# The first image row's PV products among the next pair's scores, in banded attention on one core

**Profile.** One profiled execution on the slowest core, in us unless ns is written; L12 is line 12 of the kernel. 1 busy time (PEld: TensorE's weight loads), 2 busy tenths in 40 slices (PEclk: granted clock), 3 DMA queues, 4 the chain that ended last, 5 costly groups with the idle time before them and its releaser, 6 DMA issues.

```text
span 1994.6 us, 100450 instructions
## 1 busy us (share of the span) xinstructions
PE 1947.4 (98%) x43220; PEld 1678.3 (84%) x43220; DVE 1671.6 (84%) x2502; ACT 1077.1 (54%) x2836; POOL 775.2 (39%) x514
## 2 busy tenths in 40 slices
PE   7888999999999999999999999999999999999998
PEld 7767888888888888888888888888888888888887
DVE  8979898989898998988888877878787878778775
ACT  0044555565656565555656565555656565655553
POOL 0033443444444444434344443434344444444340
PEclk9989999999999999999999999999999999999999
DMA  9968666667666766655554555555555555555542
GB/s 391 354 172 246 180 183 191 186 170 199 181 188 170 197 181 181 179 151 148 141 157 133 156 140 153 146 148 152 139 160 139 156 138 156 139 155 144 150 128 86
DMA packets 551720, 342.19 MB, mean 172 GB/s; under 512 B 284304, under 2 KB 547344, under 8 KB 547600
## 3 DMA queue, kind: packets, MB, share of 16 engines
q1 hardware_dynamic: 551696, 341.93, 61.6%
HBM read 203.43 MB, written 67.11 MB: 136 GB/s over the span
## 4 chain that ended last, share of the span: by engine, by line
PE 90%; DVE 4%; DMA 3%; issue 2%; ACT 1%; SPq 0%; POOL 0%; DVEq 0%; ACTq 0%; POOLq 0%
PE ring L435 78%; PE ps_o L435 11%; DMA stat_x<-in_x 3%; PE ring L446 1%; DVE nat_moments L780 1%; DVE res L944 0%; DVE prob L957 0%; DVE x_turn L911 0%; DVE total L952 0%; DVE probT L962 0%; DVE moments L773 0%; DVE oT L936 0%; ACT ps_o L664 0%; DMA res<-in_x 0%; DMA out<-res 0%
## 5 line engine op out<-in xcount | busy, mean ns | idle before, releaser
L435 PE MATMUL ring<-xT,w_hi 128*128 128x512 f32 x3088 | 980.5, 399 | 3.0 <-POOLq L768 2.2
L435 PEld LDWEIGHTS ring<-xT,w_hi 128*128 128x128 f32 x3088 | 563.1, 189 | 126.0 <-POOLq L768 2.4
L664 ACT ACTIVATE ps_o<-score,peak 128x64 f32<-128x64 f32 x2048 | 508.9, 306 | 190.5 <-DVE oT L936 184.8
L435 PE MATMUL ring<-xT,w_lo 128*128 128x512 f32 x1544 | 608.5, 394 | 0.0
L671 ACT ACTIVATE oT<-ps_o 128x1024 fp32r<-128x1024 f32 x128 | 131.5, 1027 | 612.4 <-PE ps_o L435 612.4
L729 POOL TENSOR_TENSOR res<-res,b_out 128x1024 f32<-128x1024 f32 x128 | 308.4, 2410 | 372.2 <-DMA res<-in_x 372.2
L742 POOL CAST xT<-x_turn 128x1024 fp32r<-128x1024 f32 x127 | 132.1, 1040 | 685.4 <-PE ring L435 672.2
L435 PE MATMUL ring<-wo_hi,oT 128*128 128x256 f32 x2064 | 386.6, 280 | 2.4 <-DVE oT L936 2.4
L435 PEld LDWEIGHTS ring<-xT,w_lo 128*128 128x128 f32 x1544 | 290.7, 188 | 67.0
L435 PEld LDWEIGHTS ring<-wo_hi,oT 128*128 128x128 f32 x2064 | 325.3, 189 | 8.1 <-DVE oT L936 2.6
L944 DVE TENSOR_TENSOR res<-ring,res 128x1024 f32<-128x1024 f32 x128 | 156.7, 1224 | 180.9 <-PE ring L435 180.6
(11 more groups left out here) (85 smaller groups left out, 1893.4 us busy)
## 6 DMA issues: line engine op xcount, KB each, us to landing
xr<-in_x SPq DMA_DIRECT2D x512, 128.0 KB, 3.2
res<-in_x SPq DMA_DIRECT2D x128, 512.0 KB, 4.0
out<-res SPq DMA_DIRECT2D x128, 512.0 KB, 3.4
k_swap<-k_sb SPq DMA_DIRECT2D x256, 144.0 KB, 2.4
stat_x<-in_x SPq DMA_DIRECT2D x32, 1024.0 KB, 7.3
nat_x<-in_x SPq DMA_DIRECT2D x32, 1024.0 KB, 6.1
q_swap<-q_sb SPq DMA_DIRECT2D x256, 128.0 KB, 2.3
w_in<-in_w_in_t SPq DMA_DIRECT2D x1, 768.0 KB, 8.3
```

Of the source, the lines that this page charges most:

```text
L435: return pe.matmul(o, l, r, start=start, stop=stop)
L664: last = act.activation(exps[:, n // BB, n % BB], score[:, n], ACT.Exp, bias=peak[:, n:n + 1], scale=-1.0)
```

**Old kernel.**

| what | value |
|---|---|
| time, median of 3 runs | 1995.39 us (1991.81 to 1995.92) |
| profiled execution: its own time | 1996.36 us |
| profiled execution: span | 1994.6 us |
| granted TensorE clock, mean | 0.992 of full |
| TensorE matmul busy | 1947.4 us (98%) |
| TensorE weight load busy | 1678.3 us (84%) |
| VectorE busy | 1671.6 us (84%) |
| ScalarE busy | 1077.1 us (54%) |
| GpSimd busy | 775.2 us (39%) |

**Task.**

```python
g = v.reshape(B_, H_, W_, G, C_ // G)               # G = 32 groups
m = jnp.mean(g, axis=(1, 2, 4), keepdims=True)
s = jnp.var(g, axis=(1, 2, 4), keepdims=True)
gn = ((g - m) / jnp.sqrt(s + eps)).reshape(v.shape)
...
qkv = x2 @ w_in.T + b_in
q, k, v = (heads(q), heads(k), heads(v))
scores = jnp.einsum('bhid,bhjd->bhij', q, k) / jnp.sqrt(jnp.asarray(D, x.dtype))
keep = jnp.abs(i - j) <= band                       # band = 16
scores = jnp.where(keep, scores, -jnp.inf)
attn = jax.nn.softmax(scores, axis=-1)
out = jnp.einsum('bhij,bhjd->bhid', attn, v)
y = out @ w_out.T + b_out
...
x = x + y
```

**Patch.** PV is cut by image rows. The first row's products of pair t-1 stand among the scores of pair t: after each group of eight score products, four PV products of one block of keys, and the ninth block behind the last group; the second row's follow as a stage of their own. The waits ahead of the scores now include those for the first half of the probabilities and for the wrapped x of t+1; three waits ahead of PV become one, with a count worked out at the step's start. Each row has two adjacent banks of ps_o, and the two readers of ps_o (high and low part) follow that order. A pad ahead of wo_hi and wo_lo grows from 16 to 112 elements of each partition, which puts them at 192 modulo 512 bytes.

```diff
@@ -165,7 +165,7 @@
         q_swap = sb("q_swap", [P, KH, HB, QB])
         k_swap = sb("k_swap", [P, KH, WINDOW])
 
-        sb("half", [P, LINE])
+        sb("apart", [P, 7 * LINE])
         wo_hi = sb("wo_hi", [P, TOGETHER, KH, C], F32R)
         wo_lo = sb("wo_lo", [P, TOGETHER, KH, C], F32R)
 
@@ -305,6 +305,9 @@
         def at_step(t, n):
             return t.turn is None and t.fixed == n
 
+        def of_rows():
+            return ps_o[:].rearrange("p (s k) n -> p s k n", k=KH)[:, :, :, 0:SEQ]
+
         def stand_alone(eng, idle, pair):
 
             if pair.turn is not None:
@@ -494,8 +497,8 @@
 
             def project_q(pair):
                 weights_split(pair, 1)
-                pe.wait_ge(x_wrapped, pair.counts())
                 if at_step(pair, 0):
+                    pe.wait_ge(x_wrapped, 1)
                     pe.wait_ge(stat_taken, 4 * CHUNKS)
                 else:
 
@@ -534,13 +537,18 @@
                 assert n * 2 == size
                 return ap.rearrange("p (a b) -> p a b", b=n)[:, ::-(RING // n - 1)]
 
-            def scores(pair):
-                pe.wait_ge(k_kept, pair.counts(KH))
+            def scores_beside_v(pair, first_turned):
+
+
                 pe.wait_ge(swapped, pair.counts(SWAPS * 16))
 
                 pe.wait_ge(y_kept, (pair - 2 + NONE_Y).counts())
+
+                pe.wait_ge(x_wrapped, (pair + 1).counts())
+                pe.wait_ge(p_turned, first_turned)
                 stand_alone(pe, pe_idle, pair)
                 at = pair.slot(2)
+                keys = key_blocks()
 
                 for n in range(HB):
                     for s, (q, k) in enumerate(((q_swap, k_swap), (q_sb, k_sb))):
@@ -550,27 +558,35 @@
                             blk = HB * s + n
                             o = ring[QB * h:QB * (h + 1), KH * at + s].rearrange("p (n k) -> p n k", k=KB)
                             last = mm(o[:, n], q[lanes, h // 2, blk], window(k[lanes, h // 2], QB * blk, KB))
-                last.then_inc(s_done, 1)
-
-            def weigh_v(pair):
-                pe.wait_ge(p_turned, pair.counts(2) + NONE_P)
-                pe.wait_ge(v_turned, (pair + NONE_V).counts())
-
-                pe.wait_ge(olo_made, (pair - 1 + NONE_O).counts())
+                    if n == HB - 1:
+                        last.then_inc(s_done, 1)
+                    weigh_block(pair - 1, 0, keys[n])
+                weigh_block(pair - 1, 0, keys[HB])
+
+            def key_blocks():
+
+
+                return list(range(0, HB + 1, 2)) + list(range(1, HB, 2))
+
+            def weigh_block(pair, s, m):
+                first, end = max(m - 1, 0), min(m + 1, HB)
+                for h in range(HEADS):
+                    c = h % 2 if s else 1 - h % 2
+                    p0 = KB * (HB * s + m) - QB * (m > 0)
+                    lanes = slice(QB * h, QB * (h + 1))
+                    last = mm(ps_o[D * c:D * (c + 1), KH * s + h // 2, QB * first:QB * end],
+                              v_sb[lanes, pair.slot(2), (HB * s + m) % NB], probT[lanes, p0:p0 + QB * (end - first)],
+                              start=m == 0, stop=m == HB - 1)
+                return last
+
+            def weigh_v(pair, turned, rows=(1,)):
+                pe.wait_ge(p_turned, turned)
+
+
                 stand_alone(pe, pe_idle, pair)
-                at = pair.slot(2)
-
-
-                for m in list(range(0, HB + 1, 2)) + list(range(1, HB, 2)):
-                    first, end = max(m - 1, 0), min(m + 1, HB)
-                    for s in range(TOGETHER):
-                        for h in range(HEADS):
-                            c = h % 2 if s else 1 - h % 2
-                            p0 = KB * (HB * s + m) - QB * (m > 0)
-                            lanes = slice(QB * h, QB * (h + 1))
-                            last = mm(ps_o[D * c:D * (c + 1), TOGETHER * (h // 2) + s, QB * first:QB * end],
-                                      v_sb[lanes, at, (HB * s + m) % NB], probT[lanes, p0:p0 + QB * (end - first)],
-                                      start=m == 0, stop=m == HB - 1)
+                for m in key_blocks():
+                    for s in rows:
+                        last = weigh_block(pair, s, m)
                 last.then_inc(o_done, 1)
 
             def project_out(pair):
@@ -599,10 +615,14 @@
             pe.wait_ge(fin_dve, DEVIATIONS[0] + 3)
             pe.wait_ge(unused_cleared, 3)
 
+            pe.wait_ge(olo_made, NONE_O)
+
             def step(t):
+
+                turned = pe.snap((t - 1).counts(2) + NONE_P)
                 project_v(t)
-                scores(t)
-                weigh_v(t - 1)
+                scores_beside_v(t, (t - 1).over(1) * 2 + 1 + NONE_P)
+                weigh_v(t - 1, turned)
                 project_q(t + 1)
                 project_k(t + 1)
                 project_out(t - 1)
@@ -611,7 +631,7 @@
             with pe.Fori(0, PAIRS // BODY) as turn:
                 for k in range(BODY):
                     step(Pair(k, turn))
-            weigh_v(Pair(PAIRS - 1))
+            weigh_v(Pair(PAIRS - 1), 2 * PAIRS + NONE_P, (0, 1))
             project_out(Pair(PAIRS - 1))
 
         @block.scalar
@@ -668,7 +688,7 @@
             def o_high(pair):
                 act.wait_ge(o_done, (pair + UNUSED).counts())
                 act.wait_ge(y_done, (pair - 1 + UNUSED).counts())
-                act.activation(oT[:, 0].rearrange("p k (s q) -> p (k s) q", q=SEQ), ps_o[:, :, 0:SEQ],
+                act.activation(oT[:, 0].rearrange("p k (s q) -> p s k q", q=SEQ), of_rows(),
                                ACT.Identity).then_inc(ohi_made, 1)
 
             act.wait_ge(first_in, 16 * FIRST)
@@ -933,8 +953,8 @@
 
             def o_low(pair):
                 dve.wait_ge(ohi_made, pair.counts())
-                dve.tensor_tensor(oT[:, 1].rearrange("p k (s q) -> p (k s) q", q=SEQ), ps_o[:, :, 0:SEQ],
-                                  oT[:, 0].bitcast(F32).rearrange("p k (s q) -> p (k s) q", q=SEQ), ALU.subtract
+                dve.tensor_tensor(oT[:, 1].rearrange("p k (s q) -> p s k q", q=SEQ), of_rows(),
+                                  oT[:, 0].bitcast(F32).rearrange("p k (s q) -> p s k q", q=SEQ), ALU.subtract
                                   ).then_inc(olo_made, 1)
 
             def keep_y(pair):
```

**Forecast.** TensorE was taken to bound the kernel, with scores and PV staying at 3.1 us a pair. Fewer waits giving back 13 to 19 us, against 6 to 13 us for four-tile PV, made about 5 us faster: 1990 us, range 1960 to 2038.

**After the run.** The kernel now needs 14.3% more time.

The changed kernel took 2276.49 us (2274.08 to 2282.24, 4 runs) against 1993.6 us before in the same comparison: ratio 1.1431, 95% interval 1.1407 to 1.1454. It is 282.9 us slower, 2.21 us for each of the 128 pairs.

The account below looks back on a forecast made before the run.

Parts of the forecast that it names:

- That TensorE bounds the kernel, and that an earlier PV relieves no wait worth having: Whole kernel: TensorE busy 98% of the span; its wait for the second half of the probabilities cost 2.3 us in 1,400.
- By 11.4 ns each the two stages stay at 3.1 us: Scores and PV of each pair: the 272 matmul instructions stay as they are, so their time on TensorE does too.
- The strongest way to the other side: Scores and PV: 16 switches a pair may drain, 0.32 us a pair, 41 us, giving about 2035 us; slower overall 0.38.
- Fewer waits between short products give back 13 to 19 us: Between scores and PV, and at the next projection's first two matmuls: 0.1 to 0.15 us a pair given back.
- The second row's PV, on four of eight tiles, costs 0.05 to 0.1 us more a pair, at most 0.36: Second row's PV stage: 72 instructions cost at most 1.2 us against 0.84, likely 6 to 13 us more in all.
- Nothing counted for the shifted wo_hi and wo_lo: Output projection's factors, moved by the larger pad: no gain or loss was put into the forecast.

**Why the prediction was wrong.**

The forecast was 1990 us, with 1960 to 2038 as range, and the kernel took 2276.5 us against 1993.6 before. The main cause of the loss: each change between scores (tiles of 64 rows by 32 columns) and PV (the probabilities' product with v, tiles of 32 by 64) holds TensorE for about 0.15 us, in which no matmul starts, and the new order has 15 such changes in each of 128 pairs where there was one. With the first row's PV moved behind the scores in one piece, all else kept, the kernel took 2040.6 us: 236 us of the 283 were those fourteen changes. With 7 changes a pair in place of 15 it took 2117.0 us, 0.156 us for each one taken away. (The 236 us come to 0.13 us each, as an unbroken stretch of 128 scores runs 0.3 us a pair slower than four of 32.)

- **That TensorE bounds the kernel, and that an earlier PV relieves no wait worth having**: right. TensorE has 93% of the chain after, and there was nothing to win on the other side, since its wait for the second half of the probabilities had cost 2.3 us in 1,400 before.
- **"By 11.4 ns each the two stages stay at 3.1 us"**, for the 272 matmul instructions of scores and PV: this step failed, and it is the one that lost the forecast. The mean of instructions that follow their like was carried over to an order in which they do not. The two stages took 5.38 us a pair. Within a round the spacing is even shorter, some 8 ns between scores, but two holds of 0.15 us stand beside every 24 instructions. The rows of before had a hold in the mean already: the 1.41 us of the scores end with it, so the scores behind the first 32 start about every 10 ns and not every 12 as was read (1201.66 to about 1202.65 for 96). The Trainium skill, TensorEngine Tiling (Array Packing), section Tiling Modes, under Key Properties, says that changing the tiling mode, and not just the tile, drains the engine. The runs agree: the hold of 0.15 us is there at every change between the two shapes, and an order in which neighbouring scores and PV share no row of the array took 3267.6 us, one in which they do 3267.4 us. That it is the shape, and not what else changes with it, was not separated by a run; where operands change and the shape stays, between the last projection and the output projection, there is no hold (0.23 us from start to start, as usual there).
- **The strongest way to the other side, 16 switches between score and PV tiles that may each have to drain, at 0.02 us each beyond the slack**: the mechanism was named as a rival, not used in the forecast, and its size missed by a factor of seven. The 0.02 us rested on no row. The trace before had better ones: 0.14 us between the last score and the first PV, and 0.11 us more than usual at the first two projection matmuls behind PV. Both were read as the price of waits. At 0.14 us, fourteen changes in 128 pairs come to 251 us, close to what was lost.
- **Fewer waits between short products give back 13 to 19 us**: this step failed too. With the fewer waits kept and the order of products put back, the last four scores stood 0.20 us ahead of PV and the first two matmuls of the projection behind PV took 0.58 us, against 0.19 and 0.58 before. No wait was in them that the change took away. The first is the same hold: in the changed kernel it is as long in the middle of the loop, with no wait beside it (0.17 us from the last four scores to PV). That the extra 0.11 us of the second belongs to the change of shape as well is argued and not shown.
- **The second row's PV, on four of eight tiles, costs 0.05 to 0.1 us more a pair, at most 0.36**: too small. For the whole of PV, one row at a time, it was 2.16 us against 1.68 for 144 instructions, or 0.48 us a pair; by the same spacing (15.0 ns against 11.7, the hold behind PV counted in both) the second row's 72 alone cost 0.24 us. The bound was kept, the likely value was not, and the first row's 72 were given nothing. With both rows in turn on eight tiles again, the kernel went from 2040.6 to 1986.3 us.
- **Nothing counted for the shifted wo_hi and wo_lo (the output projection's factors)**: missed by about 10 us. The larger pad alone made the kernel before faster, 1982.8 us, ratio 0.9947 (0.993 to 0.9963), through 0.08 to 0.09 us a pair in the output projection.

The sum as measured, in differences from before: 236 us for the changes of shape, 54 us for the idle tiles, and 6 to 9 us given back, which the pad alone can account for: about 283 us. The 236, the 54 and the 6 us are steps from one kernel to the next, so that they add up is no further proof.

**What to carry to other kernels.**

Products of different tile shapes are kept in long stretches of one shape; interleaving them is priced at 0.15 us a change for these tiles, read from the distance between the last start of one stretch and the first of the next, and the finer the interleaving the worse. A distance that stands at a stage's border beside a wait is not the wait's until a run without the wait shows it. A mean per instruction holds only for the neighbours that it was measured with, and a busy share of 98% doesn't show holds, so starts are what to subtract.

**What the runs showed of the hardware.**

- A change between tiles of 64 by 32 and of 32 by 64 holds TensorE also where the tiles before and behind it share no rows: 3267.6 against 3267.4 us. It costs about 0.15 us at a granted clock of 1.00, whether 8 or 32 instructions stand between. At a granted clock of 0.50 the last two scores stand 0.25 us ahead of PV (2519.68 to 2519.93) where they stand 0.16 us ahead at 1.00 (2514.79 to 2514.95).
- Scores on eight tiles can start every 8 ns for at least 32 instructions (0.27 us), and then settle at about 10 ns (96 in 0.99 us); with 16 or 32 of them after a hold, all go at the faster pace.
- In the two kernels with rounds of 12 instructions, scores on four tiles, the granted clock went between 2.4 and 1.2 GHz (mean 0.78 over 1,000 to 3,000 us). With rounds of 24 instructions, scores on eight tiles and the same kind of holds, it was 1.00 from 1,000 to 2,000 us. What in the rounds decides it was not separated.
- A pad of 384 bytes more ahead of wo_hi and wo_lo shortened the 24 output matmuls from 2.82 to 2.74 us. What in the layout does that stays open.
